# A decoder layer in two query tiles: tile 1's attention steps between single blocks of tile 0's network, lower parts on GpSimd, tile 0's output in two halves

## The diff under test

The list of each engine is put in another order from the end of the self-attention on. Transpositions, queries, scores, values and the output of tile 1's attention stand between single steps of hidden blocks of tile 0, for which `relative_values`, `hidden` and `network_out` take a range of steps. The filler matmul (`keep_busy`) is gone. GpSimd makes the lower parts of tile 0's gated values and of the second hidden layer's weights, which VectorE made before. The output of tile 0 is computed in two halves of two batches around the last two gates of tile 1.

```diff
             def hidden(layer, f, o, steps=range(NO)):
...
-                for k in range(NO):
+                for k in steps:
...
-                last.then_inc(ready, 1)
+                if NO - 1 in steps:
+                    last.then_inc(ready, 1)
...
TensorE:
             relative_values(1, 1)
-            relative_values(1, 0)
+            relative_values(1, 0, (0, 1))
             turn_x(1, 0)
-            keep_busy(1)
+            relative_values(1, 0, (2, 3))
             gate(0, 0)
             gate(0, 1)
             gate(0, 2)
+            gate(0, 3)
+            hidden(0, 0, 0, (0, 1, 2))
             turn_heads(1)
-            gate(0, 3)
+            hidden(0, 0, 0, (3,))
             attention_out(1)
-            hidden(0, 0, 0)
+            hidden(0, 0, 1)
+            hidden(0, 0, 2, (0, 1))
             turn_x(0, 1)
-            hidden(0, 0, 1)
+            hidden(0, 0, 2, (2, 3))
             cross_q(1)
-            hidden(0, 0, 2)
+            hidden(0, 0, 3, (0,))
             cross_scores(1)
-            hidden(0, 0, 3)
+            hidden(0, 0, 3, (1, 2, 3))
             turn_probabilities(1, 0)
+            hidden(1, 0, 0, (0, 1))
             turn_probabilities(1, 1)
-            hidden(1, 0, 0)
+            hidden(1, 0, 0, (2,))
             cross_values(1)
-            hidden(1, 0, 1)
+            hidden(1, 0, 1, (0, 1))
             cross_out(1)
+            hidden(1, 0, 1, (2,))
+            hidden(1, 0, 0, (3,))
+            hidden(1, 0, 1, (3,))
             hidden(1, 0, 2)
+            turn_x(1, 1)
             hidden(1, 0, 3)
-            turn_x(1, 1)
-            network_out(0)
-            for o in range(NO):
-                gate(1, o)
+            gate(1, 0)
+            gate(1, 1)
+            network_out(0, (0, 1))
+            gate(1, 2)
+            gate(1, 3)
+            network_out(0, (2, 3))
...
ScalarE:
-            copy_relative_values(1, 0)
             copy_x(1, 0)
+            copy_relative_values(1, 0)
             silu_gate(0, 0)
             silu_gate(0, 1)
             upper_gated(0, 0)
+            upper_gated(0, 1)
             silu_gate(0, 2)
-            copy_heads(1)
-            upper_gated(0, 1)
             silu_gate(0, 3)
             upper_gated(0, 2)
+            upper_gated(0, 3)
             copy_hidden_weights(1, 0)
-            upper_gated(0, 3)
+            copy_hidden_weights(1, 1)
+            copy_heads(1)
+            gelu(0, 0, 0)
+            gelu(0, 0, 1)
             copy_x(0, 1)
-            copy_hidden_weights(1, 1)
-            gelu(0, 0, 0)
+            gelu(0, 0, 2)
             copy_q(1)
-            gelu(0, 0, 1)
-            gelu(0, 0, 2)
             cross_exp(1, 0)
             cross_exp(1, 1)
-            gelu(0, 0, 3)
             copy_probabilities(1, 0)
             copy_probabilities(1, 1)
+            gelu(0, 0, 3)
+            copy_context(1)
             gelu(1, 0, 0)
-            copy_context(1)
...
GpSimd:
+            for o in range(NO):
+                lower_gated(0, o)
-            for b in range(B):
+            for b in range(3):
                 turn_mask(1, b)
             reciprocal_deviation(0, 1, 0)
             reciprocal_deviation(0, 1, 1)
+            turn_mask(1, 3)
             second_residual(1)
+            for part in range(2):
+                lower_hidden_weights(1, part)
...
VectorE:
+            cut_x(0)
             turn_relative(1, 0)
-            cut_x(0)
             turn_relative(1, 1)
-            add_shifts(1, (0, 1))
             gated(0, 0)
-            add_shifts(1, (2,))
+            add_shifts(1, (0,))
             gated(0, 1)
-            lower_gated(0, 0)
-            add_shifts(1, (3,))
-            divide_heads(1)
-            lower_gated(0, 1)
+            add_shifts(1, (1,))
             gated(0, 2)
             gated(0, 3)
-            lower_gated(0, 2)
-            lower_gated(0, 3)
+            add_shifts(1, (2, 3))
+            divide_heads(1)
             moments(0, 1, 0)
             moments(0, 1, 1)
-            lower_hidden_weights(1, 0)
             normed(0, 1, 0)
+            cut_hidden(0, 0)
             normed(0, 1, 1)
-            cut_hidden(0, 0)
-            lower_hidden_weights(1, 1)
             cut_hidden(0, 1)
+            cut_hidden(0, 2)
             mask_scores(1, 0)
             mask_scores(1, 1)
-            cut_hidden(0, 2)
             cut_hidden(0, 3)
...
```

More of the change, by code:

```diff
@@ L548, in turn_values, with relative_values @@
                 last.then_inc(pv_turned, 1)
-            def relative_values(f, half):
-                if half == f:
+            def relative_values(f, half, steps=range(4)):
+                if half == f and 0 in steps:
                     pe.wait_ge(exp_near, B * G * (f + 1))
@@ L555, in relative_values @@
                         pe.wait_ge(slide_centred, 2)
-                if f == 1:
+                if 0 not in steps:
+                    pass
+                elif f == 1:
                     pair_free("rv", 2 * f + half)
@@ L562, in relative_values @@
                 bank = bank_of("rv", 2 * f + half)
-                for e in range(4):
+                for e in steps:
                     kk = 4 * half + e
@@ L576, in relative_values @@
                                       slide[:, u % 2, u // 2 * DK:(u // 2 + 4) * DK], p, start=(border == 0), stop=(border == bordering))
-                last.then_inc(relv_ready, 1)
+                if 3 in steps:
+                    last.then_inc(relv_ready, 1)
             def turn_heads(f):
@@ L641, in cross_values @@
                 last.then_inc(cT_ready, 1)
[L645 to L648, removed]
             def cross_out(f):
@@ L673, in gate, with hidden @@
                 last.then_inc(gate_ready, 1)
-            def hidden(layer, f, o):
+            def hidden(layer, f, o, steps=range(NO)):
                 given, ready = ((gate_done, mid1_ready), (mid1_cut, mid2_ready))[layer]
-                if layer == 0 and o % 2 == 0:
+                if layer == 0 and o % 2 == 0 and 0 in steps:
                     pe.wait_ge(gate_read, NO * f + 3 + o // 2)
-                for k in range(NO):
+                for k in steps:
                     c = k * HID + o * P
@@ L687, in hidden, with network_out @@
                                   start=(k == 0 and n == 0), stop=(k == NO - 1 and n == 2))
-                last.then_inc(ready, 1)
-            def network_out(f):
+                if NO - 1 in steps:
+                    last.then_inc(ready, 1)
+            def network_out(f, batches=range(B)):
                 if f == 0:
                     pe.wait_ge(w3_scaled, 1)
-                    for b in range(B):
+                    for b in batches:
                         for k in range(NO):
@@ L973, in _ @@
             copy_relative_values(1, 1)
+            copy_x(1, 0)
             copy_relative_values(1, 0)
-            copy_x(1, 0)
             silu_gate(0, 0)
@@ L978, in _ @@
             upper_gated(0, 0)
+            upper_gated(0, 1)
             silu_gate(0, 2)
-            copy_heads(1)
-            upper_gated(0, 1)
             silu_gate(0, 3)
             upper_gated(0, 2)
+            upper_gated(0, 3)
             copy_hidden_weights(1, 0)
-            upper_gated(0, 3)
+            copy_hidden_weights(1, 1)
+            copy_heads(1)
+            gelu(0, 0, 0)
+            gelu(0, 0, 1)
             copy_x(0, 1)
-            copy_hidden_weights(1, 1)
-            gelu(0, 0, 0)
+            gelu(0, 0, 2)
             copy_q(1)
-            gelu(0, 0, 1)
-            gelu(0, 0, 2)
             cross_exp(1, 0)
             cross_exp(1, 1)
-            gelu(0, 0, 3)
             copy_probabilities(1, 0)
             copy_probabilities(1, 1)
+            gelu(0, 0, 3)
+            copy_context(1)
             gelu(1, 0, 0)
-            copy_context(1)
             gelu(1, 0, 1)
             gelu(1, 0, 2)
+            copy_x(1, 1)
             gelu(1, 0, 3)
-            copy_x(1, 1)
             silu_gate(1, 0)
             silu_gate(1, 1)
[L1005 to L1008, removed]
+            upper_gated(1, 0)
+            upper_gated(1, 1)
+            silu_gate(1, 2)
+            silu_gate(1, 3)
+            upper_gated(1, 2)
+            upper_gated(1, 3)
             for layer in range(2):
@@ L1111, in turn_mask, with lower_hidden_weights, lower_gated @@
                                  ALU.mult).then_inc(mask_turned, 1)
+            def lower_hidden_weights(layer, part):
+                pool.wait_ge(h_upper_set[layer], part + 1)
+                c = slice(part * 2 * HID, (part + 1) * 2 * HID)
+                gp.tensor_tensor(h_part[layer][1][:, c], h_whole[layer][:, c], h_part[layer][0][:, c],
+                                 ALU.subtract).then_inc(h_cut[layer], 1)
+            def lower_gated(f, o):
+                pool.wait_ge(gate_upper, NO * f + o + 1)
+                gp.tensor_tensor(hid[f][:, 0, 1, o, :], gated_at[f][o], hid[f][:, 0, 0, o, :],
```

(14 more changed lines are left out.)

## The computation

```python
scores = (einsum("bihd,bjhd->bhij", Q, K) + einsum("bihd,ijd->bhij", Q, rel_k)) / sqrt(8)
attn = softmax(scores)
att = (einsum("bhij,bjhd->bihd", attn, V) + einsum("bhij,ijd->bihd", attn, rel_v)) @ Wo.T + b_o
x = layernorm(x + att)
q, k, v = x @ xWq.T + bq, ctx @ xWk.T + bk, ctx @ xWv.T + bv
x = layernorm(x + softmax(mask(q @ k.T / sqrt(128))) @ v @ xWo.T + bo)
h = silu(x @ w1.T * s1) * (x @ w2.T * s2)
h = gelu(h @ h1.T * t1)
h = gelu(h @ h2.T * t2)
x = layernorm(x + h @ w3.T * s3)
```

## Baseline

| | before |
|---|---|
| median of 3 runs (lowest to highest) | 255.8 us (254.56 to 256.0) |
| the profiled execution: its time / its span | 254.72 / 252.9 us |
| PE busy | 201.8 us (80%) |
| DVE busy | 165.1 us (65%) |
| ACT busy | 125.7 us (50%) |
| POOL busy | 89.3 us (35%) |
| mean granted clock of PE | 0.928 |
| chain that ended last, by engine | DVE 40%, PE 39%, ACT 10%, issue 4%, DMA 3% |

### Profiler output for the unedited kernel

How to read it: one execution, slowest core, us unless ns; L and a number is a source line. 1 busy time by engine, 2 the same in 40 slices (tenths; PEclk the granted TensorE clock), 3 DMA queues, 4 the chain that set the end, 5 groups by cost and what they waited for, 6 DMA issues and landing times.

```text
span 252.9 us, 4804 instructions
## 1 busy us (share of the span) xinstructions
PE 201.8 (80%) x1906; PEld 148.7 (59%) x1906; DVE 165.1 (65%) x353; ACT 125.7 (50%) x197; POOL 89.3 (35%) x149
## 2 busy tenths in 40 slices
PE   1962978777898788992969699666798999889990
PEld 0442755555465666672837576444576888568790
DVE  6994899998999956379674557768354052622505
ACT  2530665772055588554455971544479324564220
POOL 6540022360876474427784222341700020000303
PEclk9995799999579999997699979999799999999998
DMA  5799778401000000050400040200000000000101
GB/s 153 218 226 221 194 191 247 146 3 31 0 5 0 3 18 18 3 165 5 134 34 0 3 166 4 83 0 3 0 0 0 3 1 0 0 0 3 43 0 41
DMA packets 13774, 14.95 MB, mean 59 GB/s; under 512 B 1592, under 2 KB 10936, under 8 KB 13368
## 3 DMA queue, kind: packets, MB, share of 16 engines
q1 hardware_dynamic: 13560, 13.86, 18.9%
q10 hardware_dynamic: 192, 0.79, 1.5%
HBM read 12.34 MB, written 2.29 MB: 58 GB/s over the span
## 4 chain that ended last, share of the span: by engine, by line
DVE 40%; PE 39%; ACT 10%; issue 4%; DMA 3%; SPq 1%; POOL 1%; POOLq 0%; DVEq 0%; ACTq 0%
PE ps L686 13%; DVE mq L1227 13%; PE ps L575 4%; DVE R L1250 4%; DVE mr L1230 3%; DVE q_st L1181 3%; DVE catt L1277 3%; DMA q_st<-q_way 2%; PE ps L530 2%; DVE relt L1265 2%; PE ps L511 2%; PE ps L470 2%; PE ps L671 2%; DVE ps L1247 2%; PE ps L546 2%
## 5 line engine op out<-in xcount | busy, mean ns | idle before, releaser
L1227 DVE TENSOR_REDUCE mq<-ps 128x2 f32<-128x512 f32 x64 | 41.0, 683 | 6.1 <-PE ps L490 6.1
L686 PE MATMUL ps<-hid,h_upper 128*128 128x512 f32 x128 | 42.2, 411 | 3.3 <-DVE hid L1372 1.6
L1090 POOL TENSOR_SCALAR rstd<-mv 128x2 f32<-128x2 f32 x12 | 3.8, 314 | 78.5 <-DVE mv L1320 78.1
L686 PEld LDWEIGHTS ps<-hid,h_upper 128*128 128x128 f32 x128 | 23.7, 193 | 10.9 <-DVE hid L1372 3.0
L857 ACT ACTIVATE poth<-ps 128x512 f32<-128x512 f32 x32 | 19.0, 593 | 21.5 <-DVE ps L1247 18.2
L490 PE MATMUL ps<-k_st,q_st 128*128 128x256 bf16 x128 | 26.2, 310 | 3.2 <-DVE mq L1227 2.5
L686 PE MATMUL ps<-hid,h_lower 128*128 128x512 f32 x64 | 25.3, 395 | 0.0
L842 ACT ACTIVATE R<-ps 128x1024 f32<-128x1024 f32 x16 | 16.1, 1025 | 15.7 <-PE ps L470 15.7
L1250 DVE TENSOR_TENSOR R<-ps,R 128x512 f32<-128x512 f32 x32 | 21.9, 685 | 0.3
L511 PE MATMUL ps<-flat,k_st 128*128 128x128 bf16 x256 | 22.0, 234 | 0.0
L1075 POOL COPY flat<-q_st 128x512 bf16<-128x512 bf16 x32 | 21.3, 671 | 0.0
(11 more groups left out here) (146 smaller groups left out, 423.0 us busy)
## 6 DMA issues: line engine op xcount, KB each, us to landing
k_st<-k_way SPq DMA_DIRECT2D x18, 128.0 KB, 2.9
h_whole<-in_h SPq DMA_DIRECT2D x2, 1024.0 KB, 4.9
q_st<-q_way SPq DMA_DIRECT2D x12, 128.0 KB, 3.3
q_way<-q_part SPq DMA_DIRECT2D x4, 192.0 KB, 4.1
k_way<-k_part SPq DMA_DIRECT2D x4, 192.0 KB, 3.9
k_st<-k_way ACTq DMA_DIRECT2D x6, 128.0 KB, 4.9
slide<-in_relv SPq DMA_DIRECT2D x1, 768.0 KB, 5.4
xT_sb<-in_xT SPq DMA_DIRECT2D x2, 256.0 KB, 3.6
```

Source lines behind the costliest of these rows:

```text
L686: last = mm(ps[:, BANKS[f][o], :], h_part[layer][m][:, c:c + P], hid[f][:, layer, a, k, :], start=(k == 0 and n == 0), stop=(k == NO - 1 a ...
L1227: v.tensor_reduce(mq[:, at, h:h + 2], ps[:, n % 2, :].rearrange("p (h j) -> p h j", h=2), AX.X, ALU.max).then_inc(nat_read, 1)
```

## Measured

The kernel now needs 3.6% less time.

The changed kernel takes 246.15 us (median of 4 runs, 245.63 to 246.51) against 255.28 us (median of 4 runs, 254.56 to 256.0). The ratio is 0.9641 with a 95% interval of 0.9601 to 0.9681: 9.1 us less. The forecast was 244.8 us, with a range of 240.5 to 249.5. All ratios here compare the means of the fast runs of both kernels, timed side by side (three of the ten runs of the kernel with the halved output alone and one of the six with the light lower parts were in a slower state and are not in them), so they can differ by 0.2% from a ratio of the medians.

A forecast was written before the change was run, and what follows sets the result against it. TensorE was taken to bound the span from about 160 to 243 us, five waits making 8.4 us; stepping the order gave 243.5 to about 230 us, less 2 to 3 us: 11 us off 255.8, so 244.8 us, range 240.5 to 249.5.

The forecast's parts named there:

- the low granted clock behind one wait: TensorE after the 2.65 us wait: granted clock 0.62 for three microseconds, usually 1.00; cost about 1.1 us more.
- the smaller waits: TensorE, same stretch as the five main waits: smaller ones add about 2.5 us.
- The order stepped through: New order stepped through with the forecast's durations: start of the last output matmuls moves from 243.5 to about 230 us.
- handovers: Handovers between engines, left out of the stepping, and slower work while VectorE and GpSimd run together: take 2 to 3 us.
- the wait of 2.65 us: TensorE, tile 1's first norm, covered by one hidden block; about one and a half further blocks (some 4 us) go in front.
- The earlier cut of x: The cut of x stood behind a transposition of 1.25 us; in the new order the third gate starts near 163.3 us.
- the third gate: TensorE: starts near 163.3 us and waits about 1.2 us for the first gating behind two transpositions.
- The halved output covers the waits of tile 1's gates: Tile 0's output in two halves around tile 1's gates: covers both waits of those gates.
- The weights' lower parts: Second layer's weights on GpSimd: some 2.5 us each, done near 184 us, just when needed.
- The last k step of the first hidden block: Waits about 1 us, as a lower part on GpSimd takes 1.28 us against 0.69 us on VectorE.
- the scores of tile 1: TensorE, tile 1's attention scores: wait about 0.8 us for the copied queries.
- tile 1's divided heads: TensorE's turn of tile 1's heads, standing between gates: its wait of 1.73 us is among the five taken out.

The follow-up runs named there:

- the light lower parts: The changed kernel, with GpSimd subtracting only 32 of 512 columns of tile 0's four lower gated parts, the rest zeros: 242.65 us, ratio 0.9453.

## Looking back

### Why the prediction was right, and which term of it was too small

The forecast was 244.8 us, 11 us off; the time is 246.15 us, inside the range, 9.1 us under the time before.

**The gain is TensorE's idle time, and the order fills it: shown.** This is the main cause. The forecast was that from the end of tile 0's cross-attention to the last output matmuls TensorE carries the time, and that the change is worth the waits which it takes out there. That stretch fell from 92.2 to 82.2 us. TensorE's idle time in it fell from 11.4 to 4.9 us; the dropped filler matmul was 1.0 us; the other 2.4 us are shorter matmul time, of which the forecast had 1.1 us, for the low granted clock behind one wait. With GpSimd's part undone and only the order left, the kernel took 245.21 us, the same as the whole change within the measurement. With GpSimd's part put alone into the kernel before, it took 257.57 us (ratio 1.0034, 1.0001 to 1.0067).

**The sum behind the 244.8 us does not hold together.** Its terms take out 8.4 + 2.5 + 1.1 + 1.0 = 13.0 us (the smaller waits, put at 2.5 us, are 2.9 us by the list of waits) and give back 1 + 1.2 + 0.8 = 3.0 us, which leaves 10.0 us. The order stepped through gave 13.5 us (243.5 to 230), and 2 to 3 us for handovers were taken from that. Taken from the 10.0 us, they would have made it 7 to 8 us and a time near 248 us. Where the stepping found the other 3.5 us is not known. That the forecast came within 1.4 us is in part luck.

**One and a half hidden blocks in front of the norm's transposition: the largest single item tried.** The forecast counted the wait of 2.65 us and 1.1 us for the low granted clock behind it. With just this item put back behind the transposition the changed kernel took 252.49 us, 6.3 us more. In its trace 3.5 us are waits for the norm, and most of the rest is matmuls at half clock, 1.3 us of them ahead of the moved item and not caused by it. The clock cost more than the one fall that the trace of before held.

**The earlier cut of x.** The forecast had the third gate near 163.3 us; it came at 164.32 us in a trace that ran 0.9 us late by then. The way to the first gate is 2.7 us shorter: the filler (1.0 us) and the 2.08 us wait for the cut behind it are both gone. Neither part was tried by itself.

**The halved output covers the waits of tile 1's gates: true only together with the other parts.** Gates, tile 0's output and tile 1's layers took 4.0 us less. With the output in one piece, all else as changed, that stretch was 2.1 us longer in the trace, 0.6 us of it waits, and the time 248.43 us. The halves alone in the old order took 256.21 us against 256.51 us: there the first gate waited 2.02 us for the cut of x, which the output matmuls had covered.

**GpSimd's times, and what came back.** The forecast took 1.28 us for a lower part; they took 1.49 us. The weights' lower parts were forecast at 2.5 us each and done just in time: 2.59 us each, done at 186.9 us, used from 188.1 us, with no wait. The last k step of the first hidden block was forecast to wait 1 us for its lower part; the third waited 0.68 us, and the last did not wait. The third gate waited 1.08 us (forecast 1.2), and the scores of tile 1 0.46 us (forecast 0.8). Together that is 2.2 us against 3.0.

**What was too small: "handovers between engines, and slower work while VectorE and GpSimd run together should take 2 to 3 us".** The stepped-through order put the last output matmuls at 230 us; they started at 234.35, or 233.5 without the late start, so the term was 3.5 us. Its largest part is one wait, for tile 1's divided heads (its attention output divided by the sums of the softmax). The forecast counted this wait, 1.73 us before, as taken out; it was 2.06 us. Two shift sums of VectorE just ahead of the division took 3.41 us instead of 1.5, because GpSimd was making lower parts. With those subtractions cut to 32 of 512 columns the sums took 1.53 us and the heads came 1.9 us earlier. That is not all of the wait: 1.12 us of it remained in that run, and with the lower parts back on VectorE it was 2.08 us, the sums at 1.53 us again but VectorE's own subtractions in front of them. So the new order itself leaves too much VectorE work ahead of the heads, wherever the lower parts are made. The size of the slowing could have been read in the trace of before, where the same sum once ran beside a GpSimd addition (GpSimd, then VectorE):

```profile
114.98 1.70 POOL L1097 TENSOR_TENSOR xb<-xb,rows 128x512 f32<-128x512 f32 x1
```

```profile
115.60 1.63 DVE L1277 SCALAR_TENSOR_TENSOR catt<-relt,con,catt 128x512 f32<-128x512 f32 x1
...
117.96 1.52 DVE L1277 SCALAR_TENSOR_TENSOR catt<-relt,con,catt 128x512 f32<-128x512 f32 x2
```

One sum took 1.63 us there, two took 1.52 us after it. The Trainium skill, SBUF — State Buffer, section "Who interferes with whom", says that a VectorE instruction with two SBUF inputs contends with a GpSimd instruction that reads SBUF, while one with at most one SBUF input outside the two-port modes does not. The trace agrees with both halves: the sums of two SBUF tensors were stretched from 0.75 to about 1.7 us, and the gating with one input in PSUM kept its 0.75 us beside the same GpSimd work. VectorE is not always the one that gets slower: the two sums from 117.96 us kept 0.76 us each while a GpSimd copy beside them took 0.71 us instead of 0.30.

### What to carry to other kernels

When in-order engines hand work to each other, list the waits of the bounding engine and put independent work ahead of each item that waits. Check for each moved item what had been covering its inputs: halving the output alone took the cover from the cut of x and gained nothing. Moving a two-input SBUF operation to GpSimd while VectorE runs others of that kind was no relief here: 5.2 us of VectorE's work moved, its busy time fell by 0.9 us, and the time with that work left on VectorE was the same (245.21 against 246.15 us). Look in the trace for one place where they already overlap, and take that duration.

### What the runs showed of the hardware that was not expected

A wait of 2.1 us of TensorE at the same place was followed by a granted clock of 1.00 in the changed kernel's profile, and by 0.75 and 0.68 and by 0.50 (the level of 1.2 GHz) in two experiments whose matmul order was the same up to there; in a third, with the lower parts on VectorE, it was 1.00 again. The clock behind a short wait thus differs between executions, and a wait can cost more than its length: a step of three matmuls took 1.28 us against 0.69. Runs of one kernel spread by up to 5.4 us (the halved output alone: 254.5 to 259.93 us in 10 runs; the kernel before: 254.68 to 258.28 us in 23). How much of that spread is the clock was not measured.
